# Expert weights multiplied into U in PSUM before silu, in the dense chunks of a two-layer block

**Profiler page.** How to read it: one execution, slowest core, us unless ns; L and a number is a source line. 1 busy time by engine, 2 the same in 40 slices (tenths; PEclk the granted TensorE clock), 3 DMA queues, 4 the chain that set the end, 5 groups by cost and what they waited for, 6 DMA issues and landing times. The chain is left out here.

```text
span 695.6 us, 12640 instructions
## 1 busy us (share of the span) xinstructions
PE 628.9 (90%) x3603; PEld 343.3 (49%) x3607; DVE 470.2 (68%) x1518; ACT 369.6 (53%) x1008; POOL 252.4 (36%) x267
## 2 busy tenths in 40 slices
PE   6999999999999988999999978999877789878985
PEld 2664444544444434444534434354554567646754
DVE  7865775667835777875777876667772556675566
ACT  3445455456446456467456566645556546663560
POOL 5246232222231144332134423213610432554383
PEclk9999999999999999999999999999989899999998
DMA  8105478753685237545445620516312354652033
GB/s 302 54 1 188 160 251 258 249 182 96 200 315 178 92 117 227 202 153 173 153 152 182 203 90 1 208 25 105 86 40 59 107 123 121 159 156 84 32 115 99
DMA packets 91228, 99.06 MB, mean 142 GB/s; under 512 B 30478, under 2 KB 81774, under 8 KB 90734
## 3 DMA queue, kind: packets, MB, share of 16 engines
q10 hardware_dynamic: 45840, 46.40, 20.5%
q1 hardware_dynamic: 39950, 37.21, 18.2%
q0 software_dynamic: 5376, 14.69, 6.7%
HBM read 27.96 MB, written 64.03 MB: 132 GB/s over the span
## 5 line engine op out<-in xcount | busy, mean ns | idle before, releaser
L1867 POOL TENSOR_TENSOR hl<-scr,hh 128x512 f16<-128x512 f32 (+2 forms) x100 | 117.7, 1177 | 298.1 <-ACT hh L1260 295.4
L1290 ACT ACTIVATE RING<-zbuf 128x16 f32<-128x16 f32 x512 | 111.0, 217 | 168.4 <-DVE zbuf L1725 161.3
L710 PE MATMUL G<-xT,W 128*128 128x512 f16 (+2 forms) x600 | 146.2, 380 | 7.3 <-ACT scr L1249 4.6
L710 PE MATMUL U<-xT,W 128*128 128x512 f16 (+2 forms) x600 | 147.1, 382 | 0.0
L710 PE MATMUL Y<-hh,W 128*128 128x512 f16 x352 | 120.3, 383 | 14.9 <-POOL hl L1867 13.8
L1725 DVE TENSOR_TENSOR_SCAN zbuf<-gam,RING 128x32 f32<-128x32 f32 x282 | 76.7, 272 | 41.8 <-ACT RING L1290 39.9
L1737 DVE TENSOR_TENSOR scr<-scr,U 128x512 f32<-128x512 f32 (+2 forms) x100 | 67.3, 673 | 47.3 <-PE U L710 30.1
L710 PEld LDWEIGHTS G<-xT,W 128*128 128x128 f16 (+3 forms) x600 | 59.8, 102 | 72.9 <-issue 6.5
L710 PEld LDWEIGHTS U<-xT,W 128*128 128x128 f16 (+3 forms) x600 | 61.7, 103 | 69.0 <-issue 1.0
L1725 DVE TENSOR_TENSOR_SCAN zbuf<-C,RING 128x32 f32<-128x32 f32 x230 | 50.6, 220 | 49.6 <-ACT RING L1290 47.1
L1249 ACT ACTIVATE scr<-G 128x512 f32<-128x512 f32 (+2 forms) x100 | 58.8, 588 | 46.4 <-PE G L710 43.4
(11 more groups left out here) (199 smaller groups left out, 843.1 us busy)
## 6 DMA issues: line engine op xcount, KB each, us to landing
xrows<-zeros ACTq DMA_DIRECT2D x15, 1280.0 KB, 6.0
yrows<-zeros ACTq DMA_DIRECT2D x12, 1536.0 KB
stage<-weights SPq DMA_DIRECT2D x20, 384.0 KB
yrows<-scr POOLq DMA_DIRECT2D x48, 128.0 KB
yrows<-zeros ACTq DMA_DIRECT2D x3, 1408.0 KB
stage<-weights SPq DMA_DIRECT2D x14, 256.0 KB
parked<-RING SPq DMA_DIRECT2D x1, 3520.0 KB, 12.7
W<-parked SPq DMA_DIRECT2D x1, 3520.0 KB, 11.4
```

What stands on the lines that cost most here:

```text
L710: last = nc.tensor.matmul(bank_, w(wp), act(ap), start=start and n == 0, stop=stop and n == count - 1)
L1290: nc.scalar.activation(RING[:, (t + 1) % RING_T, ::2], zbuf[:, 1::2], ACT.Tanh).then_inc(state_done, 1)
L1867: nc.gpsimd.tensor_tensor(hl[rows, a, :], h32[a][rows, :], hh[rows, a, :], ALU.subtract)\
```

**Timings so far.**

- time, median of 3 runs: 692.08 us (690.83 to 695.29)
- the profiled execution: time, span: 697.34 us, 695.6 us
- busy share of the span: TensorE 90%, VectorE 68%, ScalarE 53%, GpSimd 36%
- 56 to 486 us (dense chunks): TensorE busy 408.4 of 430 us
- 486 to 695 us (units, output): TensorE busy 172.5 of 209 us
- L1249 ScalarE, silu: 588 ns mean
- L1867 GpSimd, tail of h: 1177 ns mean

**Reference program.**

```python
cw = jnp.zeros((T, E), jnp.float32)
cw = cw.at[jnp.arange(T)[:, None], topk_idx].add(topk_w)
for e in range(E):
    g = h @ w_gate[e].T
    u = h @ w_up[e].T
    out = jax.nn.silu(g) * u @ w_down[e].T
    y = y + cw[:, e:e + 1].astype(x.dtype) * out
# the recurrence of the second layer, 512 steps for 4 sequences:
def step(state, u_t):
    s = jnp.tanh(u_t + state * gamma + beta)
    return (s, s)
```

**Modification.**

`routed` goes, and `weighed` comes: it multiplies the spread weights into U, in place in PSUM, at the place where `gated` stood, at the end of a chunk. `gated` moves to the place where `routed` stood, after the first step of the next chunk, and writes h. The semaphore h_done becomes weighed_done, h_head waits for gated_done, and the waits that guard CS use weighed_done. The shared chunks of the second layer keep `gated` alone.

```diff
@@ ScalarE: h_head
-                if isinstance(n, int) and kind(n) == "S":
-                    act.wait_ge(gated_done, dense_units(n) + 1)
-                    if n < DENSE0 + 2:
-                        act.wait_ge(bias_made, 2 * (n - DENSE0 + 1))
-                else:
-                    act.wait_ge(h_done, n + 1)
+                act.wait_ge(gated_done, (dense_units(n) if isinstance(n, int) else n) + 1)
+                if isinstance(n, int) and DENSE0 <= n < DENSE0 + 2:
+                    act.wait_ge(bias_made, 2 * (n - DENSE0 + 1))
                 nc.scalar.activation(hh[rows, a, :], h32[a][rows, :], ACT.Copy).then_inc(hhead_done, 1)
@@ VectorE: gated, routed/weighed
                 dve.wait_ge(silu_done, dense + 1)
-                dve.wait_ge(up_done, dense + 1)
+                if not isinstance(n, int) or n < DENSE0:
+                    dve.wait_ge(weighed_done, n + 1)
+                else:
+                    dve.wait_ge(up_done, dense + 1)
...
                 nc.vector.tensor_tensor(h32[a][rows, :], sg[a][rows, :], U[a][rows, :], ALU.mult).then_inc(gated_done, 1)
-            def routed(phase, n, a):
-                dve.wait_ge(gated_done, n + 1)
+            def weighed(phase, n, a):
+
+                dve.wait_ge(up_done, n + 1)
                 dve.wait_ge(spread_copied, phase + 1)
-                nc.vector.tensor_tensor(h32[a], h32[a], spread_slot(phase), ALU.mult).then_inc(h_done, 1)
+                nc.vector.tensor_tensor(U[a][:, :], U[a][:, :], spread_slot(phase), ALU.mult).then_inc(weighed_done, 1)
@@ VectorE: a pair of chunks
                         step_and(HALF * a)
-                        if a or not isinstance(k, int) or k:
-                            routed(phase, n + a - 1, 1 - a)
-                        elif phase:
-                            routed(phase - 1, n - 1, 1)
+                        if a or phase or not isinstance(k, int) or k:
+                            gated(n + a - 1, 1 - a)
                         for i in range(1, HALF - 1):
                             step_and(HALF * a + i)
-                        gated(n + a, a)
+                        weighed(phase, n + a, a)
                         step_and(HALF * a + HALF - 1)
@@ VectorE: the first unit of the second layer
-                    routed(BLOCKS - 1, n - 1, 1)
+                    gated(n - 1, 1)
```

More of the change, by code:

```diff
@@ L261, in build @@
         gated_done = sem("gated_done")
-        h_done = sem("h_done")
+        weighed_done = sem("weighed_done")
         hhead_done = sem("hhead_done")
@@ L650, in load_tiles @@
                 if r == RING_XG // 2:
-                    sp.wait_ge(h_done, DENSE0)
+                    sp.wait_ge(weighed_done, DENSE0)
                 if r >= RING_XG:
@@ L1199, in spread @@
                 if phase > 1:
-                    act.wait_ge(h_done, (phase - 1) * CH0)
+                    act.wait_ge(weighed_done, (phase - 1) * CH0)
                 nc.scalar.activation(spread_slot(phase), C[:, :], ACT.Copy).then_inc(spread_copied, 1)
```

**Predicted.** The prediction took TensorE to bound the dense chunks (56 to 486 us), and about half of its 13.8 us of waits for hl, 6.5 us, to go: 692.1 - 6.5 = 685.5 us, range 678 to 692 us.

**After the run.** New time over old: 0.9894, so faster.

The changed kernel took 685.89 us (median of 6 runs, 684.1 to 687.7), the kernel before in the same rounds 692.75 us (690.83 to 695.29). The ratio is 0.9894, with a 95% interval of 0.9874 to 0.9913: 1.1% faster. The profiled execution took 686.68 us, its span is 685.0 us.

What follows compares the result with a forecast made beforehand.

Steps and rivals of the forecast that it cites:

- the pair of rows that the forecast read for the second half: Dense chunks before the change: beside GpSimd's subtraction the multiplication reading U from PSUM still took 0.69 us, undisturbed 0.68 us.
- The size of VectorE's saving: Weight multiplication in the dense chunks: 0.68 us each in place of 0.879, 88 times, so VectorE gives back 17.5 us.
- About 0.2 us a chunk: VectorE in the dense chunks: the 17.5 us come to about 0.2 us a chunk, ahead of hh and hl.
- How much of it reaches the end: TensorE's 21 waits for hl in the dense chunks: about half of their 13.8 us goes, taken as 6.5 us.
- the lower bound: TensorE's 21 waits for hl: each shortens by at least its own chunk's 0.2 us, which makes 4 us.
- The rival, U's bank held longer: Dense chunks: TensorE's next product waits for U's bank, 0.1 us in each of 88 chunks, 701 us; slower by over 1%: 0.07.

**Why the prediction was right.**

**The main cause.** The changed kernel is 1.1% faster (685.89 against 692.75 us) because the second of VectorE's two multiplications per chunk no longer reads both its inputs from SBUF while GpSimd reads SBUF for the tail of h. With the old order of the multiplications kept and only the product between them put into PSUM, the kernel took 685.75 us, ratio 0.989. With the new order kept and that product put back into SBUF, it took 692.12 us, ratio 0.9982. The order does nothing that can be measured; the place of the product does it all.

**The mechanism, read from the traces.** The forecast said that a multiplication with both inputs in SBUF is stretched beside GpSimd's subtraction and that one reading PSUM is not. That is what the traces show, though the pair of rows that the forecast read for the second half had VectorE beginning first, and there neither multiplication is stretched. In the kernel before, 42 of the 88 multiplications with the weights overlapped an instruction of GpSimd and averaged 1.10 us, the other 46 took 0.68 us. Where GpSimd's f16 tail subtraction or the like had begun first, VectorE's multiplication ended 0.53 to 0.56 us after that instruction's end, however much of it was left: it was held up almost until GpSimd was done, not slowed in proportion. Where VectorE was first, it kept 0.67 to 0.69 us, and in four such cases GpSimd's tail subtraction took 1.6 us in place of 1.157. Beside GpSimd's issue of an indirect DMA (1.72 us long) the multiplication kept 0.67 us. The multiplication that reads U from PSUM averaged 0.68 us beside GpSimd in 37 cases and never took over 0.69, for instance where the subtraction had begun 0.27 us before it. The Trainium skill states this in "SBUF — State Buffer", section "Who interferes with whom": "A DVE instruction with two SBUF inputs contends with a GpSimd instruction that reads SBUF", and one with at most one SBUF input, outside the modes that use both ports, does not. The traces agree: beside a subtraction of GpSimd, with two SBUF inputs one of the two instructions was held up, with one neither was. What GpSimd reads while it issues an indirect DMA, and what the ports inside are, no run here shows.

**The size of VectorE's saving.** The forecast was 0.68 us for each of the 88 multiplications, 17.5 us in all; the trace has 686 ns and 77.4 - 60.4 = 17.0 us. What I left out is the other side: GpSimd's subtraction fell from 1177 to 1158 ns on average, since it is held up no longer either (100 x 0.019 = 1.9 us). What of that reached the end was not separated.

**"About 0.2 us a chunk".** This step of the forecast was wrong as a picture, though the sum came out. The saving is not spread over the chunks. In chunks 0 to 43 the multiplication was stretched 7 times (0.72 and 0.75 us on average in the two quarters), in chunks 44 to 87 it was 22 times, 0.98 and 1.08 us on average. In 20 of the 22 the subtraction had begun 0.28 to 0.38 us earlier. The timeline suggests why: ScalarE first rounds hh (to 269.47 us), which starts the subtraction at 269.56, and then runs the tanh (from 269.45) that VectorE's scan waits for, behind which the multiplication starts at 269.84. That this common beat is the cause was not tested. So of 17.0 us about 15.4 lie in the second half, and there also lie 7.2 of the 7.9 us by which the dense chunks shortened.

**How much of it reaches the end.** The forecast took about half of TensorE's 13.8 us of waits for hl, 6.5 us (692.1 - 6.5 is 685.6, where it wrote 685.5); the median time fell by 6.9 us, to 685.89. The size is right, but the way to it is not, and that part was luck. The waits for hl did fall by 6.0 us, to 7.8. But 3.0 of these are two waits, of 2.2 and 1.7 us, that shrank to 0.4 each because a new wait for U of 1.6 and of 1.5 us now stands ahead of them. All the waits of TensorE that the profile lists in the dense chunks came down from 20.2 to 16.1 us, 4.1 us, where the chunks became 7.9 us shorter. And the step behind the lower bound, that each wait shortens by at least its own chunk's 0.2 us, is wrong: laid side by side in the two timelines, ten of the 21 waits are as long as before within 0.02 us, one of 1.05 us among them. The gain lies beside the stretched multiplications, in part in the chain of scans and tanhs: behind one of them ScalarE's tanh waited 0.76 us for its scan in place of 0.29, and the chunk under way took 4.94 us, in the changed kernel 4.19.

That most of VectorE's time is hidden was then shown directly: with the weights' multiplication left out altogether, 60.4 us of VectorE's work fewer, the kernel took 682.46 us, only 3.4 us less than the changed kernel, and TensorE still waited 7.4 us for hl. Once the collisions are gone, what is left of VectorE's two multiplications is nearly all hidden. Why chunks 44 to 65 turned 6.6 us of saving into 1.5 us, and chunks 66 to 87 8.8 us into 5.7, was not isolated; half was an estimate, and it held for the sum.

**The rival, U's bank held longer.** The forecast named a slower kernel at 701 us if TensorE had to wait for U in every chunk. The wait exists, 3.1 us in two places of the changed kernel, but costs nothing that shows in the medians: with the product in SBUF and the bank given back after the first multiplication, the waits for U (2.6 us) vanished, the waits for hl rose from 10.5 to 14.0 us, and the ratio to the kernel before was 1.0001 against 0.9982. TensorE would stand at the down product right behind it anyway. At the first of the two places the held bank even saved about 1 us, which the forecast did not have. There the kernel before left TensorE idle for 2.1 us in one piece (68.6 to 70.7 us), and the granted clock was 0.53 in the 3.5 us behind it; with the product into U in the middle of the idle time it stayed at 1.00. So it is in all four traces with the bank held longer and in neither of the two without, one execution each. Elsewhere the clock took time from the changed kernel (0.62 from 403.5 to 408 us, where the kernel before had 1.00), and the means over the span are 0.977 and 0.975: the clock does not explain the gain of 1.1%.

**What to carry to other kernels.**

When VectorE and GpSimd run side by side, list for each long VectorE instruction how many of its inputs lie in SBUF, and compare its mean with its shortest duration: 879 against 658 ns gave this one away, while its neighbour of the same size that reads PSUM never went over 0.69 us. If a product's input is in PSUM already, leaving the product there (in either order) cost some 8 ns here and takes the instruction out of the collision, provided the bank's later release falls ahead of a wait that TensorE has anyway. Such a saving counts only where the chain through VectorE sets the pace, so read it from that stretch: here 15 of 17 us lay in one half of the chunks, about half of them came through, and removing 60 us more brought only 3.4. And don't check a forecast by the sum of one wait alone: here the wait for hl fell by 6.0 us, of which 3.0 had only moved to another wait.

**What the runs showed of the hardware.**

- The hold-up has a fixed tail that I had not expected: in the kernel before, whatever was left of GpSimd's instruction (0.17 to 1.0 us), the held VectorE multiplication ended 0.53 to 0.56 us after it, less than its own 0.68 us.
- A multiplication in place in PSUM (U<-U,CS) took 673 to 700 ns, 686 on average, in the changed kernel, against 678 ns on average for the same one with its result in SBUF, in the run that put the product there: some 8 ns more.
- An idle time of TensorE of 2.1 us in one piece (68.6 to 70.7 us of the kernel before) was followed by 3.5 us at a granted clock of 0.53, one of 2.2 us (69.7 to 71.9 us, with the bank given back early) by 0.61 from 72.6 to 77.0 us, and one of 2.0 us before 403.5 us of the changed kernel by 0.62. But 2.2 us before 406.3 us of the kernel before and 1.7 us before 188.6 us were followed by 1.00. What decides between them was not tested.
